# Edge stage of a graph-attention and mixture-of-experts layer: all four message tiles of a group scaled on ScalarE

## What was changed

`DT`, the number of tiles that GpSimd scales, goes from 1 to 0. ScalarE scales all four tiles (16 instructions a group); GpSimd's `message` and its semaphore `s_msg` are gone, also from TensorE's wait ahead of the sums. In `gather` the wait for `s_msga` moves from ahead of the second to ahead of the first gather of a group, as `t == DT` now holds for t = 0.

```diff
--- before.py
+++ after.py
@@ -29,7 +29,7 @@
 LAST = N - (NT - 1) * P
 GT = 4
 GE = GT * P
-DT = 1
+DT = 0
 NG = (E + NT * (GE - 1)) // GE
 TT = NG * GT
 CHUNK = 16
@@ -262,7 +262,7 @@
         s_piecep, s_piecet, s_z, s_zused = sem("s_piecep"), sem("s_piecet"), sem("s_z"), sem("s_zused")
         s_upd, s_look, s_q = sem("s_upd"), sem("s_look"), sem("s_q")
         s_fade, s_fadex, s_att, s_earg, s_ex = sem("s_fade"), sem("s_fadex"), sem("s_att"), sem("s_earg"), sem("s_ex")
-        s_msga, s_msg, s_sum, s_acc = sem("s_msga"), sem("s_msg"), sem("s_sum"), sem("s_acc")
+        s_msga, s_sum, s_acc = sem("s_msga"), sem("s_sum"), sem("s_acc")
         s_den, s_mw, s_xr, s_gnn, s_x2 = sem("s_den"), sem("s_mw"), [sem("s_xr0"), sem("s_xr1")], sem("s_gnn"), sem("s_x2")
         s_mstat, s_mstd, s_mrstd = sem("s_mstat"), sem("s_mstd"), sem("s_mrstd")
         s_xzero, s_xn3, s_xt3p, s_xt3, s_lgp, s_lg = (sem("s_xzero"), sem("s_xn3"), sem("s_xt3p"), sem("s_xt3"),
@@ -489,24 +489,11 @@
                         rows[r][:, t * ROW:(t + 1) * ROW], None, hrows,
                         bass.IndirectOffsetOnAxis(recs[r][:, 2 * t + 1:2 * t + 2], 0)).then_inc(s_row[r], 16)
 
-            def message(q, r, q4):
-
-                g = q4 * 4 + r
-                pool.wait_ge(s_ex, g + 1)
-                m = msg[r % 2].rearrange("p (t h f) -> p t h f", t=GT, f=HF1)[:, 0]
-                hv = rows[r].rearrange("p (t c) -> p t c", c=ROW)[:, 0, 0:D].rearrange("p (h f) -> p h f", f=FEAT)
-                nc.gpsimd.tensor_tensor(m[:, :, 0:FEAT], hv, m[:, :, FEAT:HF1].to_broadcast([P, HEADS, FEAT]),
-                                        ALU.mult).then_inc(s_msg, 1)
-
             for r in range(4):
                 gather(0, r)
             with pool.Fori(1, NG // 4) as q:
                 for r in range(4):
-                    message(q, r, q - 1)
-                    pool.wait_ge(s_msg, q * 4 + r - 3)
                     gather(q, r)
-            for r in range(4):
-                message(NG // 4, r, NG // 4 - 1)
 
 
             pool.wait_ge(s_acc, NG)
@@ -664,7 +651,6 @@
 
                 q2, r2, g = at(q, r, -2)
                 pe.wait_ge(s_msga, g + 1)
-                pe.wait_ge(s_msg, g + 1)
                 if later(q, g, 2):
                     pe.wait_ge(s_acc, g - 1)
                 for t in range(GT):
```

## The program it belongs to

```python
h   = (layernorm(x) @ W).reshape(N, 4, 64)
h_l, h_r = (a_l * h).sum(-1), (a_r * h).sum(-1)
e   = leaky_relu(h_l[row] + h_r[col], 0.2)
ex  = exp(e - segment_max(e, row)[row])
att = ex / max(segment_sum(ex, row)[row], 1e-16)
x   = x + segment_sum(att[:, :, None] * h[col], row).reshape(N, 256)   # the edge stage
# then a mixture of 8 experts, top 2 of them per token, 256 -> 512 -> 256:
x   = x + sum_e w[e] * (gelu(xn @ W1[e] + b1[e]) @ W2[e] + b2[e]),  xn = layernorm(x) * gamma + beta
```

## Baseline

| what | before |
|---|---|
| time, median of 3 | 7341.76 us |
| span of the profiled execution | 7336.9 us |
| PE busy | 4404.6 us (60%) |
| VectorE busy | 4195.1 us (57%) |
| ScalarE busy | 2862.1 us (39%) |
| GpSimd busy | 4350.0 us (59%) |
| gathers, L488, x1952 | 1967.0 us busy, mean 1008 ns |
| ScalarE's messages, L847, x5856 | 1442.6 us, mean 332 ns |
| sums of messages on PE, L671, x3904 | 1187.3 us, mean 455 ns |

### One profiled run, no edit

One profiled execution on the slowest core, in us unless ns is written; L12 is line 12 of the kernel. 1 busy time (PEld: TensorE's weight loads), 2 busy tenths in 40 slices (PEclk: granted clock), 3 DMA queues, 4 the chain that ended last, 5 costly groups with the idle time before them and its releaser, 6 DMA issues.

```text
span 7336.9 us, 114922 instructions
## 1 busy us (share of the span) xinstructions
PE 4404.6 (60%) x22088; PEld 3025.4 (41%) x22089; DVE 4195.1 (57%) x11374; ACT 2862.1 (39%) x10063; POOL 4350.0 (59%) x4426
## 2 busy tenths in 40 slices
PE   0000053000000799999999999999999560599950
PEld 0000031000000466666666666666666360599950
DVE  9999953000000577777777777777777742233233
ACT  0000021000000466666666666666666410355530
POOL 0388777777777666666666666666666507300027
PEclk9999997555555788888888888888888755799985
DMA  7000011000000233333333333333357602222235
GB/s 237 1 2 2 2 46 31 2 2 2 2 2 2 64 81 80 80 80 80 80 81 81 79 79 80 79 81 79 81 78 79 138 24 97 81 70 71 70 99 152
DMA packets 411709, 468.79 MB, mean 64 GB/s; under 512 B 201530, under 2 KB 334134, under 8 KB 411430
## 3 DMA queue, kind: packets, MB, share of 16 engines
q0 software_dynamic: 162688, 318.90, 19.5%
q1 hardware_dynamic: 234886, 136.30, 6.3%
q10 hardware_dynamic: 14112, 13.35, 0.5%
HBM read 357.25 MB, written 108.57 MB: 63 GB/s over the span
## 4 chain that ended last, share of the span: by engine, by line
POOL 39%; PE 32%; issue 22%; DVE 3%; DMA 2%; ACT 1%; DVEq 1%; POOLq 1%; SPq 0%; ACTq 0%
POOL table L469 20%; POOL big L488 13%; PE sums_ps L671 7%; PE zps L750 5%; PE sums_ps L769 5%; PE zps L660 4%; PE zps L659 4%; POOL ring L563 2%; PE sums_ps L646 2%; POOL ring L498 2%; PE tps L628 2%; POOL routed_x L543 1%; PE pps L635 1%; PE zps L711 1%; DMA big<-hrows,big 1%
## 5 line engine op out<-in xcount | busy, mean ns | idle before, releaser
L488 POOL DMA_INDIRECT big<-hrows,big x1952 | 1967.0, 1008 | 1067.5 <-issue 516.4
L469 POOL DMA_INDIRECT table<-ring x1568 | 1637.7, 1044 | 778.4 <-issue 494.1
L847 ACT ACTIVATE ring<-big,ring 128x64 f32<-128x64 f32 x5856 | 1442.6, 332 | 0.1
L671 PE MATMUL sums_ps<-ring 128*128 128x260 f32 x3904 | 1187.3, 455 | 2.1 <-ACT ring L847 1.3
L1171 DVE TENSOR_TENSOR ring<-iota_free,big 128x512 f32<-128x512 f32 x488 | 345.6, 708 | 1467.0 <-DMA big<-table 1197.6
L1182 DVE TENSOR_REDUCE ring<-zps 128x2 f32<-128x1024 f32 x976 | 1146.6, 1216 | 47.5 <-issue 34.3
L628 PE MATMUL tps<-ident,ring 128*128 128x128 f32 x1952 | 399.2, 343 | 1228.3 <-DVE ring L1171 1228.3
L837 ACT ACTIVATE ring<-tps 128x512 bf16<-128x512 f32 x488 | 291.3, 597 | 1697.4 <-PE tps L628 1697.4
L671 PEld LDWEIGHTS sums_ps<-ring 128*128 128x128 f32 x3904 | 844.3, 229 | 222.9 <-issue 51.9
L628 PEld LDWEIGHTS tps<-ident,ring 128*128 128x128 f32 x1952 | 319.8, 176 | 1287.4 <-issue 1263.9
L660 PE MATMUL zps<-ring,big_ident 128*128 128x512 bf16 x1952 | 802.3, 411 | 0.0
(11 more groups left out here) (191 smaller groups left out, 5779.8 us busy)
## 6 DMA issues: line engine op xcount, KB each, us to landing
big<-hrows,big POOLq DMA_INDIRECT x1952
routed_x<-zero_row SPq DMA_DIRECT2D x1, 25984.0 KB, 83.9
ring<-routed_x SPq DMA_DIRECT2D x203, 128.0 KB, 2.1
routed_y<-ring SPq DMA_DIRECT2D x203, 128.0 KB, 1.7
table<-ring POOLq DMA_INDIRECT x1568
hrows<-ring ACTq DMA_DIRECT2D x98, 133.0 KB
out_dram<-ring SPq DMA_DIRECT2D x97, 128.0 KB, 2.6
ring<-in_x_dram SPq DMA_DIRECT2D x13, 896.0 KB, 4.8
```

The lines of the kernel that those rows point to most:

```text
L469: nc.gpsimd.indirect_dma_start(table, bass.IndirectOffsetOnAxis(stage_pos[s][:, c:c + 1], 0), stage_rec[s][:, 2 * c:2 * c + 2], None).then ...
L488: nc.gpsimd.indirect_dma_start(rows[r][:, t * ROW:(t + 1) * ROW], None, hrows, bass.IndirectOffsetOnAxis(recs[r][:, 2 * t + 1:2 * t + 2], ...
L671: mm = nc.tensor.matmul(sums_ps[r2 % 2][:, 0:SUMS], onehot[r2][:, t * P:(t + 1) * P], msg[r2 % 2][:, t * SUMS:(t + 1) * SUMS], start=(t == ...
L847: ins = nc.scalar.activation(msg[r1 % 2][:, a:a + FEAT], rows[r1][:, t * ROW + h * FEAT:t * ROW + (h + 1) * FEAT], ACT.Copy, scale=msg[r1 ...
```

## Forecast, written ahead of the run

PE was taken to bound the edge stage, so the direct sum was zero; 27 to 45 us of new waits against some 15 us avoidable gave 12 to 30 us slower: 7,362 us, range 7,318 to 7,425.

## Measured

Slower: a run takes 2.0% more time than it did.

The changed kernel took 7488.36 us (median, 7467.59 to 7497.49) against 7339.74 us before: 1.0195 times as long, 95% interval 1.0179 to 1.0211, or 149 us slower. The forecast was 7362 us in a range up to 7425 us.

What follows compares the result with a forecast made beforehand.

Steps and rivals of the forecast that it cites:

- PE sets the pace: Edge stage: PE has work in all 1,200.00 us at a granted clock of 0.88; ScalarE and GpSimd have room.
- the work that moved is off its path: Edge stage: GpSimd's loss of 1.5 us and ScalarE's gain of 0.99 us per group add zero directly to PE's path.
- room for 0.99 us more in each group: ScalarE in the edge stage: four more instructions add 0.99 us, making 5.7 of 6.8 us per group.
- the danger is the start of the gathers: GpSimd's gathers: the first of four must now wait until ScalarE has finished the buffer, leaving landing some 2.6 us.
- the sign: Whole kernel: net 12 to 30 us slower; chances slower 0.45, same 0.33, faster 0.22.
- the step that said that the gathers would end as they did: One group shown: gathers end at about 4049.5 us, against 4049.73 before; PE reads the rows at 4052.33.
- The 0.5 us set down for the gather's start after the wait: GpSimd, first gather of a group: some 0.5 us to issue after ScalarE ends.
- how often PE waits: Edge stage: a 3.02 us gather stall every 177 us makes PE wait 1.5 to 2.5 us, 18 times, 27 to 45 us.
- 15 us of avoidable waits: Edge stage: of at most 21.9 us PE waited for rows before, some 15 avoidable as GpSimd catches up at once.

Runs made afterwards that it cites:

- run 24: Not a run's number: "that run" is the kernel with a wait for each tile plus five GpSimd multiplies every fourth group, 7517.81 us; 24 counts short spells.

## Looking back

### Why the prediction was wrong

**The main cause.** The gathers of a group start later against PE's reading of the rows, and PE, which has no room in this stage, stands waiting for them: 101 waits and 110.1 us in the changed kernel, 11 and 17.3 us before. The 93 us more of waits are the larger part of the 149 us; the rest goes with a lower clock, of which the end of this section tells. Two parts of the change add up to it. ScalarE's last message instruction comes 0.95 us later (16 in place of 12 instructions, 3.91 in place of 2.96 us). And all four gathers wait for it, where one of four used to go ahead, so the last one ends 5.53 us behind it in place of 4.28. The lead, which is the time from the end of a group's last gather to PE's first reading of its rows, shrank from 4.85 to 2.70 us (medians). That the start of the gathers is what costs, and not the work, is shown by the kernel in which gather t waits for tile t alone: with all 16 instructions on ScalarE and no multiply on GpSimd it has a lead of 5.28 us, 12 waits, and took 7322.95 us, a ratio of 0.9979 (0.9970 to 0.9989), against 1.0195 for the change. With the change as it is and only the first gather let go early, once ScalarE has scaled the first tile, it took 7356.85 us.

**Right: PE sets the pace, and the work that moved is off its path.** ScalarE was forecast to have room for 0.99 us more in each group, and it did (0.95 us came). The forecast put the cost of the moved work itself at zero, and the kernel with a wait for each tile shows none.

**Right: the danger is the start of the gathers, and the sign.** The forecast named the moved wait and said slower, by some 20 us; it was 149.

**Wrong: the step that said that the gathers would end as they did.** It took one group and reckoned that its last gather would end at about 4049.5 us, against 4049.73. That group came right behind a stall of 3.02 us in one of the gathers, and GpSimd was still late in it: its last gather ended 6.5 us after ScalarE's last message instruction. In the median group that was 4.28 us, and the lead 4.85 us, not 2.6. So the forecast took one of the kernel's worst groups for a usual one, saw no shift in it, and missed that the change brings most groups to such a lead. The 0.5 us set down for the gather's start after the wait measured 0.83 us, which is a small part of it.

**Wrong: how often PE waits.** The forecast had 18 waits of 1.5 to 2.5 us, one for each stall of a gather that comes every 177 us. The stalls are still there in the changed kernel: in 18 groups GpSimd stands idle for 2.09 us between the first and the second gather, where it is 0.30 us as a rule. PE waited in 15 of these 18 groups, 18.7 us in all where 27 to 45 were forecast. One of them (start us, us, engine, line):

```profile
3923.90 0.95 POOL L488 DMA_INDIRECT big<-hrows,big  x1 [2.09 <-issue]
...
3926.47 0.95 POOL L488 DMA_INDIRECT big<-hrows,big  x1 [0.30 <-ACT ring L833]
...
3929.30 0.39 PE L622 MATMUL pps<-ident_bf,big 128*12 128x128 bf16 x4 [0.96 <-DMA big<-hrows,big]
```

So that term had the right cause and was set too high, and most of the waits have another source, which the forecast hadn't: a landing that takes longer than 1.5 us (the landing is the time from the end of the fourth gather to the end of its last DMA packet). In six kernels (the one before, the changed one and the four of the table below that moved waits or instructions), 83 to 97 of the 488 groups land after more than 3 us, 3.3 to 3.6 in the median. They are nearly the same groups in each kernel, and the input tells which. The edges of the reference's seed fill 437 groups. In 47 of these and in the 51 behind them the fourth tile holds no edge, and every index in it is N, the fill value of the record table, so that the gather reads one and the same row 128 times. The landings of these 98 groups took 2.56 us or more, and all landings over 3 us are theirs; the other 390 took 1.5 us in the median and at most 2.5. Whether the repeated row makes them slow was not tested by a run. A lead of 4.85 us covers both kinds, one of 2.7 us only the quick one: 66 of the changed kernel's 102 waits (75 of 111 us) are in the 98 groups. Of the other 36, 13 are in groups with the stall and one is the first of the stage; the remaining 22 have leads of 1.7 to 2.0 us, as their gathers were late themselves, and the cause of that stays open.

The forecast also set 15 us of avoidable waits against its stalls. PE's own waits in the kernel before were 17.3 us, of which 7.2 belong to the first group of the stage and stayed in every kernel.

The Trainium skill, page Perfetto Trace Analysis, section DMA Instruction — SWDGE (GPSIMD), says that the end which the profiler shows for such an instruction is the end of writing descriptors, and not of the data's movement; the trace agrees, with 1.5 to 3.5 us of landing behind that end.

| kernel | lead, median | PE's waits for rows | groups with a wait, of the 98 | ratio |
|---|---|---|---|---|
| wait for each tile | 5.28 us | 12, 13.3 us | 11 | 0.9979 |
| before | 4.85 us | 11, 17.3 us | 10 | 1 |
| changed, first gather early | 3.94 us | 40, 39.9 us | 24 | 1.0027 |
| before, four more ScalarE instructions | 3.92 us | 43, 42.9 us | 22 | 1.0042 |
| before, wait ahead of the first gather | 3.57 us | 77, 61.6 us | 55 | 1.0066 |
| changed | 2.70 us | 101, 110.1 us | 66 | 1.0195 |

The two parts cost more together than apart: 149 us against 50 and 30. The waits explain only a part of that. They grew by 93 us with both parts, and by 44 and 26 us with one of them. The rest goes with the clock, whose mean over the stage is 0.854 with both parts and 0.869 and 0.872 with one.

**Missing: the clock.** The forecast priced a wait at its own length. In the stage the clock was at its full level for 2479.4 us before and 2481.5 us after, and at half speed (1.2 GHz) for 877.6 and 1022.2 us: all that the stage grew by was spent at the lower level. Counting a half-speed microsecond as half, the stage offered PE 2918.2 us before and 2992.6 us after. At the mean clock of before, 0.869, the latter would have taken some 3443 us; it took 3503.7. So of the 147 us some 86 are the waits themselves, and some 61 the lower clock. This split is worked out from the clock record, not measured by a run.

The record also shows where the time at the lower clock lies. The first fence has a wait of the changed kernel, the second three stretches around it (us, busy of PE, PEld, DVE, ACT, POOL, granted clock, DMA share, GB/s):

```profile
3532.69 0.59 PE L622 MATMUL pps<-ident_bf,big 128*12 128x128 bf16 x4 [0.93 <-DMA big<-hrows,big]
```

```profile
3524.40:3531.20 6.80, 6.80 (x38) 4.22 (x38) 5.54 (x19) 5.80 (x22) 4.14 (x4) 1.00 0.36 71
3531.25:3538.07 6.82, 5.89 (x18) 3.14 (x16) 3.42 (x11) 5.34 (x19) 3.78 (x4) 0.50 0.33 90
3538.10:3548.00 9.90, 9.90 (x57) 6.29 (x57) 6.85 (x23) 6.64 (x26) 4.29 (x5) 1.00 0.20 56
```

PE waited from 3531.76 to 3532.69 us, in the first moments of a half-speed spell, and that spell lasted 6.8 us where most last 3.4. The changed kernel had 45 half-speed spells of 6.8 us or more, and all 45 have a wait for rows in their first part; of its 186 short ones 8 have. The kernel before had 5 long ones, each with a wait. With rows made late in every fourth group, by five multiplies on GpSimd in the kernel with a wait for each tile, there were 40 long spells, each with a wait, against 1 without the multiplies, and the ratio to the kernel before went from 0.9979 to 1.0239 with 119 us more of waits. So waits bring long spells, though not every wait that falls into a spell does: in that run 24 of the 186 short spells have one too, and so have 17 of 197 where, in the kernel before, nothing but the wait was moved ahead of the first gather. How much of the time the long spells cost is less sure. With the wait alone moved there were 25 long spells and yet a mean clock of 0.869, as before, since longer full-speed spells stood beside them; with four more ScalarE instructions alone 3 of the 9 long spells have no wait in them; and about half of the changed kernel's waiting time (52.5 of 103.0 us) fell into full-speed time. The Trainium skill, page TensorE: Matmul & The Clock Gate, section HAM oscillation — how this bites in real kernels, tells of a kernel whose clock fell back while PE waited for DMAs and counts that loss apart from the waits. The trace agrees that the two go together, with a wait in 45 of 45 long spells. The order differs here: in 41 of the 45 the clock had fallen before PE began to wait, up to 1.8 us before, and with the wait it came back later.

### What to carry to other kernels

When a change moves where a buffer is given free, measure the lead of the refill over its reader in all groups, and compare its median and its low end with the slow landings as well as the usual ones; one group picked from a timeline can be the exception. Look for what the slow landings have in common: here they are the gathers of tiles that hold only padding, and which those are can be told from the input. Let a refill wait for the piece that it overwrites, not for the whole group: here that turned the same change from 1.95% slower into 0.2% faster. On a stage that PE fills, a wait of PE costs its length and, where it falls into a half-speed spell, often a longer spell too.

### What the runs showed of the hardware

- The landing of a group's fourth indirect gather (128 rows of 1,064 bytes) has two sizes: 1.5 us behind the end of the instruction in the median and at most 2.5 us, where the tile holds an edge, and 3.3 to 3.6 us in the median, never under 2.56, in the 98 groups where all 128 indices name one row. The other tiles show the same: in the kernel before, a second tile without an edge lands after 2.7 us in the median, one with more than 100 edges after 1.5. Whether the one repeated row is the reason was not tested by a run.
- With a semaphore wait ahead of it, a gather starts 0.83 us after ScalarE's end; a gather that waits for nothing starts 0.30 us after the one before it.
- PE busy without a break was still at half speed for about a quarter of the time: 0.88 mean clock in 1,200.00 busy us of the kernel before.
- Five multiplies of 128x256 on GpSimd, each waiting for the one before, took 3.39 us together, and the gap of 0.83 us came once, ahead of the next gather, not behind each of them as had been expected.
